# Three loads of w2 behind the small ones, the dense product behind V, and eight small tables read by marks in quarter 0

## The diff under test

w2 is loaded in three pieces (one for each group) and issued by ScalarE after its small preparations, where two halves were issued at the start. The sync queue loads the ids of quarter 0's marks and then the tables ahead of the dense inputs. The dense product comes behind V on TensorE, and its evictions behind the diagonal blocks of quarter 0 on ScalarE. In quarter 0 fields 19, 20 and 21 of group V are read by marks as well, so that quarter 0 has 18 gathers; the other quarters keep 21. `second_group(0)` therefore waits for `fetch(0)`. The marks of quarter 0 no longer wait for the pairs of w1, and `candidates_of(0)` stands at V's field 8, where it stood at 10. The diff, cut to its core:

```diff
-OF, NF, RP = 13, 5, 10
+OF, NF, RP = 13, 9, 10
+ROWS = {13: 1250, 14: 1000, 15: 1000, 16: 1250, 17: 1000, 19: 1250, 20: 1000, 21: 1250}
+SMALL = list(ROWS)
+NS, NSV = 5, 3
+NALL = NS + NSV
-FETCH_AT, LAY_AT = 10, 18
+FETCH_AT, LAY_AT = 8, 16
...
+def marked(q):
+    return SMALL[:NS if q else NALL]
+
+def until(q):
+    return NS * q + NSV * (q > 0)
+
+def gathers(q, part):
+    return [f for f in (range(U0, NU), range(V0, NUV), range(A0, F))[part] if ORDER[f] not in marked(q)]
...
 # sync queue
-            sp.wait_ge(padded, 2)
-            sp.dma_start(wt1_d[0:ND], w_top1[2 * P:]).then_inc(dense_in, 16)
-            sp.dma_start(dense[0:ND], dense_t).then_inc(dense_in, 16)
             for q in range(NQ):
-                sp.dma_start(ids_row[:, q].rearrange("a (f s) -> a f s", f=NF),
-                             bass.AP(ids_of.tensor, ids_of.offset + q * P, [[0, NA], [B, NF], [1, P]])).then_inc(row_in[q], 16)
+                for i, n in ((0, NS), (NS, NSV)) if q == 0 else ((0, NS),):
+                    sp.dma_start(ids_of_quarter[q][:, i * P:(i + n) * P].rearrange("a (f s) -> a f s", f=n),
+                                 bass.AP(ids_of.tensor, ids_of.offset + (SMALL[i] - OF) * B + q * P,
+                                         [[0, NA], [B, n], [1, P]])).then_inc(row_in[q], 16)
                 if q == 0:
-                    for f in range(NF):
-                        n = ROWS[OF + f] // RP
-                        sp.dma_start(table_sb[0:n, f], tables[OF + f].rearrange("(a b) k -> a (b k)", b=RP)).then_inc(tables_in, 16)
+                    for j, f in enumerate(SMALL):
+                        n = ROWS[f] // RP
+                        sp.dma_start(table_sb[0:n, j], tables[f].rearrange("(a b) k -> a (b k)", b=RP)).then_inc(tables_in, 16)
+                    sp.wait_ge(padded, 2)
+                    sp.dma_start(wt1_d[0:ND], w_top1[2 * P:]).then_inc(dense_in, 16)
+                    sp.dma_start(dense[0:ND], dense_t).then_inc(dense_in, 16)
...
 # TensorE
             def candidates_of(q):
                 if q == 0:
-                    pe.wait_ge(tables_in, 16 * NF)
-                    pe.wait_ge(d_out, M1)
+                    pe.wait_ge(tables_in, 16 * NALL)
                 pe.wait_ge(hot_ready, q + 1)
...
-            pe.wait_ge(w2_in[0], 16)
             for l in range(F):
-                if ORDER[l] >= F // 2:
-                    pe.wait_ge(w2_in[1], 16)
+                for c in range(3):
+                    if ORDER[l] == FIRST[c]:
+                        pe.wait_ge(w2_in[c], 16)
                 if l == FETCH_AT:
                     candidates_of(0)
...
+            pe.wait_ge(masked_ready, NALL)
+
+            pe.wait_ge(dense_in, 32)
+            for m in range(M1):
+                nc.tensor.matmul(bank[4 + m][:, 0:(NQ - 1) * P], wt1_d[:, m * P:(m + 1) * P],
+                                 dense[:, 0:NQ - 1].rearrange("p q s -> p (q s)"), start=True, stop=True).then_inc(d_filled, 1)
             pe.wait_ge(v_out, F)
-            pe.wait_ge(masked_ready, NF)
...
             def list_two(q, n):
                 n2 = q * T2 + n
+                if q == 0 and n == 1:
+                    pe.wait_ge(d_out, 1)
...
             def turn_weights():
                 pe.wait_ge(ident_made, 1)
+                pe.wait_ge(d_out, M1)
...
 # ScalarE
             act.dma_start(w1_sb[:], w1).then_inc(w1_in, 16)
-            for i in range(2):
-                ls = slice(i * F // 2, (i + 1) * F // 2)
-                act.dma_start(w2_sb[:, ls], w2_t[:, ls]).then_inc(w2_in[i], 16)
...
             nc.scalar.activation(w1_pairs[:, ONES:ONES + 1], b1, ACT.Copy).then_inc(squares_laid, 1)
+            for c in range(3):
+                ls = slice(FIRST[c], FIRST[c] + N_OF[c])
+                act.dma_start(w2_sb[:, ls], w2_t[:, ls]).then_inc(w2_in[c], 16)
             clear(1)
-            for m in range(M1):
-                act.wait_ge(d_filled, m + 1)
-                nc.scalar.activation(dense_h1[:, m, :], bank[4 + m][:, 0:(NQ - 1) * P], ACT.Identity,
-                                     bias=bt1[:, m:m + 1]).then_inc(d_out, 1)
...
             lay(0, 1).then_inc(first_diag_ready, 1)
             lay_last(0)
+            act.wait_ge(hot_ready, 1)
+            for m in range(M1):
+                act.wait_ge(d_filled, m + 1)
+                nc.scalar.activation(dense_h1[:, m, :], bank[4 + m][:, 0:(NQ - 1) * P], ACT.Identity,
+                                     bias=bt1[:, m:m + 1]).then_inc(d_out, 1)
...
 # VectorE
             def marks_of(q):
-                dve.wait_ge(row_in[q], 16)
-                if q == 0:
+                ids_q = ids_of_quarter[q]
+                first = from_first if q == 0 else from_first_2
+                dve.wait_ge(row_in[q], 16 if q else 32)
+                if q:
+                    dve.wait_ge(hot_ready, q)
+                if q == 1:
                     dve.wait_ge(squares_laid, 1)
                     dve.wait_ge(pairs_built, 1)
-                else:
-                    dve.wait_ge(hot_ready, q)
...
             def second_group(q):
-                dve.wait_ge(gathered[q][1], 16 * len(gathers(1)))
+                dve.wait_ge(gathered[q][1], 16 * len(gathers(q, 1)))
+                if q == 0:
+                    dve.wait_ge(fetch_done, 1)
```

More of the change, by code:

```diff
@@ L19 @@
 M1, M2 = N1 // P, N2 // P
-OF, NF, RP = 13, 5, 10
-ROWS = {13: 1250, 14: 1000, 15: 1000, 16: 1250, 17: 1000}
+OF, NF, RP = 13, 9, 10
[3 more added lines that the diff above has]
+NALL = NS + NSV
 NA = 125
-FETCH_AT, LAY_AT = 10, 18
+FETCH_AT, LAY_AT = 8, 16
 CLEAR = SQ * (F + 1) * NG // 2
@@ L38 @@
 ORDER = [f for c in range(3) for f in range(FIRST[c], FIRST[c] + N_OF[c])]
-assert sorted(ORDER) == list(range(F)) and FIRST[2] <= OF and OF + NF <= FIRST[2] + NA2
+assert sorted(ORDER) == list(range(F)) and all(FIRST[2] <= f < FIRST[2] + NA2 for f in SMALL[:NS])
+assert SMALL[:NS] == list(range(SMALL[0], SMALL[0] + NS)) and SMALL[NS:] == list(range(SMALL[NS], SMALL[NS] + NSV))
+assert FIRST[1] < SMALL[NS] and SMALL[-1] < FIRST[1] + NV
 LIST1 = [0, 36, 72]
@@ L52 @@
 NPART = 3
-def gathers(part):
-    return [f for f in (range(U0, NU), range(V0, NUV), range(A0, F))[part] if not OF <= ORDER[f] < OF + NF]
+def marked(q):
[4 more added lines that the diff above has]
+    return [f for f in (range(U0, NU), range(V0, NUV), range(A0, F))[part] if ORDER[f] not in marked(q)]
 G1, G2 = 4, 8
@@ L92, in build @@
         emb = sb("emb", [P, NQ, F * K])
-        ids_row = sb("ids_row", [NA, NQ, NF * P], I32)
-        hot = ids_row[:].bitcast(F32)
+        ids_first = sb("ids_first", [NA, NALL * P], I32)
+        ids_row = sb("ids_row", [NA, NQ - 1, NS * P], I32)
+        ids_of_quarter = [ids_first[:], *(ids_row[:, q] for q in range(NQ - 1))]
+        hot_of_quarter = [i.bitcast(F32) for i in ids_of_quarter]
         marks_sb = sb("marks_sb", [P, 2 + RP])
@@ L98, in build @@
         mask = sb("mask", [P, NF, NQ, RP])
-        table_sb = sb("table_sb", [NA, NF, RP * K])
+        table_sb = sb("table_sb", [NA, NALL, RP * K])
         emb_t = sb("emb_t", [P, 2, NSLOT, SQ])
@@ L112, in build @@
         w1_sb = sb("w1_sb", [P, F, F])
-        from_first = w1_sb[0:NA].rearrange("p a b -> p (a b)")[:, 0:NF * P]
         w1_pairs = sb("w1_pairs", [P, NCOL])
         wgt1 = sb("wgt1", [P, F + 1, P])
-        masked_0, masked_1, masked_2 = (a[:, o:o + NF * RP * K].rearrange("p (f b k) -> p f b k", f=NF, b=RP) for a, o in (
-            (wgt1[:].rearrange("p a c -> p (a c)"), 0), (emb_t[:].rearrange("p a f t -> p (a f t)"), 0), (v_or_prod_1, SQ * NP)))
+        masked_0, masked_1, masked_2 = (a[:, o:o + n * RP * K].rearrange("p (f b k) -> p f b k", f=n, b=RP) for a, o, n in (
+            (wgt1[:].rearrange("p a c -> p (a c)"), 0, NALL), (emb_t[:].rearrange("p a f t -> p (a f t)"), 0, NS),
+            (v_or_prod_1, SQ * NP, NS)))
         masked_of = (masked_0, masked_1, masked_2, masked_2)
@@ L135, in build @@
         dense_h1 = sb("dense_h1", [P, M1, (NQ - 1) * P])
+        from_first = dense_h1[0:NA].rearrange("p m s -> p (m s)")[:, 0:NALL * P]
+        from_first_2 = w1_sb[0:NA].rearrange("p a b -> p (a b)")[:, 0:NS * P]
         h1_sb = sb("h1_sb", [P, M1, P])
@@ L149, in build @@
         cols_in = sem("cols_in")
-        w2_in = [sem(f"w2_in{i}") for i in range(2)]
+        w2_in = [sem(f"w2_in{c}") for c in range(3)]
         mlp_in = sem("mlp_in")
@@ L282, in _ @@
                 for part in range(NPART):
-                    for f in gathers(part):
+                    for f in gathers(q, part):
                         nc.gpsimd.indirect_dma_start(
@@ L293, in candidates_of @@
                 if q == 0:
-                    pe.wait_ge(tables_in, 16 * NF)
-                    pe.wait_ge(d_out, M1)
+                    pe.wait_ge(tables_in, 16 * NALL)
                 pe.wait_ge(hot_ready, q + 1)
                 if q:
-                    pe.wait_ge(masked_ready, NF * q)
```

(46 more changed lines are left out.)

## The computation

```python
e = jnp.stack([tbl_0[ids[:, 0]], ..., tbl_25[ids[:, 25]]], axis=1)      # 512 x 26 x 32
x1 = jnp.einsum('bik,bjk,hij->bhk', e, e, W1) + b1[None, :, None]       # h = 128
x2 = jnp.einsum('bik,bjk,hij->bhk', x1, e, W2) + b2[None, :, None]      # h = 128
z = jnp.sum(jnp.concatenate([x1, x2], axis=1), axis=-1)                 # 512 x 256
h = jnp.concatenate([z, dense_ctx], axis=1)                             # 512 x 272
h = jnp.maximum(h @ W_top1 + b_top1, 0.0)                               # 512
h = jnp.maximum(h @ W_top2 + b_top2, 0.0)                               # 256
y = h @ W_top3
```

## The kernel as it stood

| what | us |
|---|---|
| median of three runs | 155.39 |
| the profiled execution's own time | 156.63 |
| its span | 154.8 |
| TensorE matmul busy | 127.9 (83%) |
| VectorE busy | 84.8 (55%) |
| ScalarE busy | 85.1 (55%) |
| GpSimd busy | 90.2 (58%) |
| gathers' share of the chain that ended last | 56% |
| TensorE waits, 38 to 125 us, put down to ScalarE's diagonal blocks | 7.8, in 2 waits |
| V on TensorE, its first ten fields from and for | 14.27, 6.08 |
| five table loads, issue on the sync queue from and for | 3.66, 7.82 |
| four evictions of the dense product on ScalarE | 0.58 each |
| folding of quarter 0's marked rows on VectorE (three adds; a fourth) | 1.87; 0.32 |

### Its profile

The page is one execution under the profiler, slowest core; times in us unless marked ns, Lnnn a source line. Parts: engine busy times, 40 slices in busy tenths (PEclk is TensorE's granted clock), DMA queues, the critical chain, the costliest instruction groups (busy, mean ns, idle before and its releaser), DMA issues.

```text
span 154.8 us, 5408 instructions
## 1 busy us (share of the span) xinstructions
PE 127.9 (83%) x2350; PEld 111.0 (72%) x2350; DVE 84.8 (55%) x264; ACT 85.1 (55%) x186; POOL 90.2 (58%) x92
## 2 busy tenths in 40 slices
PE   0069999760799597999999999998999299999993
PEld 0035666430798466997999897897989199989992
DVE  0533959799999288999950957861075602000000
ACT  4355737989345329595355877323667643460031
POOL 4777777777887877877777777777774000000000
PEclk9999999999579999999999999999999969999999
DMA  5965457811000510100111411001231000031000
GB/s 158 397 92 167 114 104 163 211 41 17 13 10 15 114 24 15 19 13 13 17 17 17 115 25 16 13 17 17 57 74 26 4 0 6 4 75 37 11 0 1
DMA packets 10175, 8.71 MB, mean 56 GB/s; under 512 B 3165, under 2 KB 8967, under 8 KB 10152
## 3 DMA queue, kind: packets, MB, share of 16 engines
q1 hardware_dynamic: 7032, 4.94, 12.9%
q0 software_dynamic: 2688, 1.38, 6.9%
q10 hardware_dynamic: 432, 2.05, 3.4%
HBM read 6.59 MB, written 0.00 MB: 43 GB/s over the span
## 4 chain that ended last, share of the span: by engine, by line
POOL 56%; PE 18%; issue 17%; DMA 4%; ACT 2%; POOLq 1%; DVE 1%
POOL emb L284 56%; PE bank L366 5%; PE bank L387 4%; DMA emb<-in_tbl,idx 2%; DMA idx<-in_ids 2%; PE bank L350 2%; ACT diag L527 1%; PE bank L434 1%; PE bank L442 1%; POOLq L84 1%; PE bank L390 1%; PE bank L411 1%; PE bank L427 1%; PE bank L424 1%; PE bank L419 1%
## 5 line engine op out<-in xcount | busy, mean ns | idle before, releaser
L284 POOL DMA_INDIRECT emb<-in_tbl,idx x84 | 88.6, 1055 | 27.3 <-issue 25.3
L480 ACT ACTIVATE sums<-bank 128x432 f32<-128x432 f32 x32 | 17.1, 533 | 25.0 <-PE bank L366 24.8
L387 PE MATMUL bank<-sums,wgt 128*128 128x128 f32 x208 | 24.3, 277 | 1.7 <-ACT sums L480 0.9
L387 PEld LDWEIGHTS bank<-sums,wgt 128*128 128x128 f32 x208 | 23.5, 192 | 2.8 <-ACT sums L480 1.8
L527 ACT ACTIVATE diag<-emb_t 32x256 f32<-32x256 f32 (+1 forms) x48 | 24.0, 500 | 0.4
L366 PE MATMUL bank<-diag,prod 128*32 128x108 f32 x512 | 17.2, 282 | 7.0 <-ACT diag L527 5.9
L366 PEld LDWEIGHTS bank<-diag,prod 128*32 128x32 f32 x512 | 14.3, 120 | 8.7 <-issue 8.4
L713 DVE STREAM_TRANSPOSE emb_t<-emb 128x256 f32<-128x256 f32 (+3 forms) x24 | 8.0, 370 | 19.4 <-DMA emb<-in_tbl,idx 19.4
L366 PE MATMUL bank<-diag,v_or_prod 128*32 128x108 f32 x512 | 16.2, 276 | 1.9 <-ACT diag L527 1.9
L324 PE MATMUL bank<-w_pairs,sums 128*128 128x352 f32 x52 | 15.9, 460 | 1.2 <-ACT v_or_prod L569 1.2
L672 DVE TENSOR_TENSOR v_or_prod<-v_or_prod 128x40 f32<-128x40 f32 (+18 forms) x71 | 16.6, 312 | 0.3
(11 more groups left out here) (89 smaller groups left out, 171.2 us busy)
## 6 DMA issues: line engine op xcount, KB each, us to landing
sums<-in_w_t ACTq DMA_DIRECT2D x2, 832.0 KB, 6.0
emb<-in_tbl,idx POOLq DMA_INDIRECT x84, 3.4
sums<-sums_raw SPq DMA_DIRECT2D x8, 160.0 KB
ids_row<-in_ids_of SPq DMA_DIRECT2D x4, 312.5 KB
wt<-in_W_top SPq DMA_DIRECT2D x2, 512.0 KB, 8.8
gram<-sums_raw SPq DMA_DIRECT2D x40, 8.0 KB
table_sb<-in_tbl SPq DMA_DIRECT2D x3, 125.0 KB
w_sb<-in_w ACTq DMA_DIRECT2D x1, 338.0 KB, 3.1
```

The costliest lines, as they stand in the source:

```text
L284: nc.gpsimd.indirect_dma_start(out=emb[:, q, f * K:(f + 1) * K], out_offset=None, in_=tables[ORDER[f]], in_offset=bass.IndirectOffsetOnAxi ...
L387: nc.tensor.matmul(z2_bank[:, 0:P], wgt1[:, l, :], sums1[:, l, :], start=(l == 0), stop=False)
L480: nc.scalar.activation(sums1[:, :, n * G1 * NG:(n + 1) * G1 * NG].rearrange("p l (t g) -> p l t g", g=NG), sum1_banks[n % 3][:, 0:G1 * W1] ...
```

## On the chip

The edit cost 6.4% of the run time.

The changed kernel takes 164.7 us (median of four runs, 164.53 to 164.85), against 156.1 us for the kernel before beside it: a ratio of 1.064, with a 95% interval of 1.057 to 1.071. It is slower. The profiled execution took 164.73 us, with a span of 162.9.

What follows compares the result with a forecast made beforehand. Two clocks were taken to bound the kernel, GpSimd's gathers and TensorE's own stream. Three gathers fewer give 3.75 us; TensorE gives its 1.95 us wait plus at least 1.8 from an earlier quarter 0: 151.8 us, between 149.8 and 154.2.

Steps and rivals of the forecast that it cites:

- the start of the marked product: TensorE, quarter 0: the product reading the small tables can begin at 15 to 18 us instead of 20.2.
- its rival: Eight table loads queue with w2; quarter 0's product waits until about 26 us, time near 159 us; slower by over 2%: 0.05.
- 9 to 10 us: TensorE: V starts as soon as w2 lands, at 9 to 10 us instead of 14.3.
- the dense product's 5.3 us: TensorE: the dense product, 5.3 us before V, moves behind V, so V need not wait for it.
- Three gathers fewer: GpSimd, quarter 0: three gathers at 1.25 us each take 3.75 us from the gather stream.
- TensorE's wait of 1.95 us: TensorE, before quarter 3's lists: the wait for its diagonal alone would give only 1.95 us of the 3.75.
- TensorE's own stream: TensorE from quarter 0 on: quarter 0 must start at least 1.8 us earlier too, and should.
- the gap behind V: TensorE, before quarter 0's lists: the dense product moves into the 5.87 us gap; lists start near 36.5 to 37.5 us.
- keep the clock up: TensorE, quarter 0's lists: the filled gap may keep the clock up; 64 matmuls took 3.11 us after it.

## Review

### Why the prediction was wrong

The prediction was 151.8 us, faster; measured were 164.7 us, 1.064 of the kernel before (1.057 to 1.071).

**The main cause: the ids and tables of three more fields, loaded on the sync queue, land too late.** The marked product, TensorE's product that reads quarter 0's small tables, cannot start before the last of them is there. With five tables, 1,000 KB of ids and tables go ahead of it, and with eight 1,625 KB; from 20 to 28 us, while the last ones were waited for, all loads together moved at 109 to 128 GB/s. The last table landed at 26.6 us, and the product started at 26.68, where it had started at 20.18 before. Taking the three tables and their work out of the changed kernel brought it from 164.7 to 155.86 us, level with the kernel before (ratio 1.009, 0.995 to 1.023). Loading the three tables and their ids into that five-table kernel again, with nothing that uses them, took it to 162.64 us (1.041, 1.019 to 1.064) and moved the start of quarter 0's lists, its main products on TensorE, by 6.0 us. What makes these loads land so late, their bytes, their small pieces or the few engines they run on, stays open: with the ids loaded over 128 partitions in place of 125, all loads together moved at 171 to 195 GB/s from 20 to 28 us, and the product started only 1.0 us earlier.

**The step that failed** is the start of the marked product, which the prediction put at 15 to 18 us and which was 26.68. It was inferred from V alone, the products of w2 that the marked product stands among: V would reach its eighth field earlier, so the product would too; the landing of eight tables had no term in the sum. The figures on the loads were at hand and not added up: five table loads needed 7.82 us of issue, about 1.6 each, though the shortest took 0.39. That hints at loads held up by what was ahead of them; no run shows what stretched the issues. The prediction named the right failure as its rival, eight tables holding the product until about 26 us, gave slower a chance of 0.05, and with 159 us put it too low.

**The rival was priced too low** because more than the wait came with it: it had the marked fields ready 6 us later, and they were ready 11.5 us later (37.3 us for 25.8). TensorE sat idle for 6.45 us, its granted clock fell to 0.57 on average in the 4 us around the product's start, and 16 matmuls took 6.88 us. With only five tables loaded, but three of them used twice to make eight fields of work, the 16 matmuls followed V without a wait and took 4.48 us at a granted clock of 1.00. That work by itself moved the lists by 2.0 us against the kernel with five tables and gave 158.87 us.

**V did not start at 9 to 10 us**, as the prediction had it, but at 12.83: w2, issued among the small loads, took 9.5 to 12.2 us to land, for 6.0 before. Putting w2 back to the start brought V to 6.06 us, but the time only to 161.96 us, since TensorE then waited 9.75 us for the tables. With the tables back to five, w2 late or early gave 155.86 and 154.66 us. The prediction also took all of the dense product's 5.3 us off the time ahead of V. About half of it stayed: V, now the first work on TensorE, took 7.39 us for its first 16 matmuls, where at the pace of before (20 in 6.08 us) they take 4.9, and the dense product took 2.74 us in its new place. Why TensorE's first work is slower is not shown.

**What starts quarter 0's lists 11.66 us later** adds up from the runs: 6.0 us for the loads of three fields, 2.0 for the work on them, 0.5 for the two together, 2.4 for w2 behind the small loads (43.02 less 40.62 us, both with five tables), and 0.8 for all the rest (40.62 less 39.82). The shares hang on the order in which the parts are taken out: with eight tables kept, w2 behind the small loads cost 3.4 us (51.48 less 48.06).

**What was right.** Three gathers fewer did end the gathers earlier, by 5.1 us where 3.75 were forecast (the 84 gathers before started 1.36 us apart on average, not 1.25, so that three are 4.1; the last 1.0 was not taken apart), and TensorE's wait of 1.95 us ahead of the last quarter's lists was gone. But the prediction itself had said that TensorE's own stream must start earlier for any more than that; it started 11.66 us later, so the stream of TensorE alone set the end. The dense product did fit in the gap behind V: from V's end to the first lists are 5.88 us before and after. It did not keep the clock up there, as the prediction thought it might: the first 64 matmuls behind it took 2.84 us, for 3.11 before. The 3.6 us that came back between first lists and end (115.0 to 111.4 us) are the 1.95, some 1.1 for the first 64 matmuls behind that wait (1.79 us for 2.93, granted clock 1.00 for 0.66) and 0.7 for a shorter wait for the sums of quarter 2, less small losses elsewhere. The prediction had counted the wait alone.

### What to carry to other kernels

When work is moved from one feeder (gathers) to another (loads and products), add up the second feeder's queue to the moment its last piece lands, before counting what the first gains; issues that take several times the shortest one's are a reason to look at when those loads land. A start that two inputs release moves only with the later one: with V 6.8 us earlier the marked product started only 3.5 us earlier, by as much as the tables did. A wait ahead of it can cost clock as well: 16 matmuls took 6.88 us behind a wait of 6.45, and 4.48 without one. Where an end hangs on two streams, shortening one is worth at most the time by which it ends after the other.

### What was not expected of the hardware

The ids of eight fields, repeated over 125 partitions, were there at 18.12 us, and the same ids over 128 partitions at 11.33 us, though they are more bytes; the DMA share at 20 to 24 us rose from 0.46 to 0.81. The loads of w2, on the other queue, did not gain by it: V, which waits for the first of them, started at 15.0 to 15.4 us in the three kernels with w2 late whose ids were there by 11.5 us, and at 12.8 in the two whose ids came at 18.1 to 18.2. Why the faster ids go with a later w2 was not tried.
